# Attention by pairs of heads, with the score matmuls of two heads alternating between the halves of the array

**Trace summary.** How to read it: one execution, slowest core, us unless ns; L and a number is a source line. 1 busy time by engine, 2 the same in 40 slices (tenths; PEclk the granted TensorE clock), 3 DMA queues, 4 the chain that set the end, 5 groups by cost and what they waited for, 6 DMA issues and landing times.

```text
span 646.6 us, 9466 instructions
## 1 busy us (share of the span) xinstructions
PE 608.3 (94%) x3522; PEld 569.7 (88%) x3522; DVE 416.0 (64%) x806; ACT 273.1 (42%) x466; POOL 183.3 (28%) x185
## 2 busy tenths in 40 slices
PE   2799999999699999999999999999979999999996
PEld 2799999999699989888899899988859999988884
DVE  5899996663686664988887864343488333445246
ACT  4332235332254345887624555522345333524102
POOL 4148888836079702434200100000020000000004
PEclk9799999999799998999999999999979999999999
DMA  9986566699974570000073545454331444362102
GB/s 229 384 192 120 101 132 127 132 230 225 228 171 130 105 121 6 1 0 2 1 163 98 99 131 153 131 164 121 98 67 32 139 126 124 119 211 89 43 0 97
DMA packets 106059, 78.23 MB, mean 121 GB/s; under 512 B 46041, under 2 KB 98884, under 8 KB 105632
## 3 DMA queue, kind: packets, MB, share of 16 engines
q1 hardware_dynamic: 95872, 62.21, 36.2%
q0 software_dynamic: 9936, 15.42, 12.6%
q10 hardware_dynamic: 208, 0.03, 0.0%
HBM read 70.68 MB, written 6.96 MB: 120 GB/s over the span
## 4 chain that ended last, share of the span: by engine, by line
PE 84%; DVE 6%; DMA 5%; ACT 3%; issue 1%; SPq 0%; DVEq 0%; ACTq 0%
PE ps L1128 26%; PE ps L1130 25%; PE ps L1129 25%; DMA raw<-in_L_gnn_wv_dram 4%; PE ps L1233 3%; PE ps L1386 1%; PE ps L1318 1%; DMA x_sb<-in_x_dram 1%; PE ps L1143 1%; DVE stats L763 1%; PE ps L1165 1%; DVE ps L750 1%; DVE b_lo L1042 1%; DVE x_sb L1052 1%; DVE ring_lo L759 1%
## 5 line engine op out<-in xcount | busy, mean ns | idle before, releaser
L1128 PE MATMUL ps<-a_hi,ring_hi 128*128 128x384 f32 (+1 forms) x352 | 120.3, 342 | 1.0 <-DVE d_act L884 0.5
L1129 PE MATMUL ps<-a_hi,ring_lo 128*128 128x384 f32 (+1 forms) x352 | 118.8, 338 | 0.0
L1130 PE MATMUL ps<-a_lo,ring_hi 128*128 128x384 f32 (+1 forms) x352 | 118.8, 338 | 0.0
L757 DVE TENSOR_TENSOR ring_lo<-raw,ring_hi 128x1024 fp32r<-128x1024 f32 (+2 forms) x56 | 67.2, 1218 | 57.4 <-ACT ring_hi L489 57.3
L417 POOL DMA_INDIRECT cells<-rows,place x48 | 74.9, 1560 | 33.1 <-DVE rows L865 18.7
L489 ACT ACTIVATE ring_hi<-raw 128x1024 fp32r<-128x1024 f32 (+2 forms) x56 | 57.5, 1047 | 58.5 <-PE ps L1130 58.5
L750 DVE STREAM_TRANSPOSE ps<-raw 128x1024 f32<-128x1024 f32 x56 | 70.0, 1252 | 16.0 <-DMA raw<-in_L_gnn_wv_dram 13.4
L494 ACT ACTIVATE ring_hi<-ps 128x1024 fp32r<-128x1024 f32 x56 | 57.2, 1021 | 35.5 <-DVE ps L750 24.4
L1128 PE MATMUL ps<-b_hi,ring_hi 128*128 128x384 f32 x192 | 65.8, 343 | 6.3 <-DVE ring_lo L759 6.3
L759 DVE TENSOR_TENSOR ring_lo<-ps,ring_hi 128x1024 fp32r<-128x1024 f32 x56 | 67.4, 1204 | 5.4 <-ACT ring_hi L494 5.3
L1128 PEld LDWEIGHTS ps<-a_hi,ring_hi 128*128 128x128 f32 (+1 forms) x352 | 67.1, 190 | 1.6 <-DVE ring_lo L759 0.8
(11 more groups left out here) (214 smaller groups left out, 1293.1 us busy)
## 6 DMA issues: line engine op xcount, KB each, us to landing
raw<-in_L_gnn_W_dram SPq DMA_DIRECT2D x22, 512.0 KB
raw<-in_L_gnn_W_self_dram SPq DMA_DIRECT2D x16, 512.0 KB
raw<-in_L_gnn_W_neigh_dram SPq DMA_DIRECT2D x16, 512.0 KB
cells<-d_act POOLq DMA_DIRECT2D x3, 1729.5 KB, 10.3
raw<-in_L_gnn_wq_dram SPq DMA_DIRECT2D x32, 128.0 KB
raw<-in_L_gnn_wiq_dram SPq DMA_DIRECT2D x32, 128.0 KB
raw<-in_L_gnn_wk_dram SPq DMA_DIRECT2D x32, 128.0 KB
raw<-in_L_gnn_wik_dram SPq DMA_DIRECT2D x32, 128.0 KB
```

The source lines that it names most:

```text
L757: eng.tensor_tensor(d, r, as32(h), ALU.subtract).then_inc(w_lo, 1)
L1128: eng.matmul(out_, l[0], r[0], start=first, stop=False)
L1129: eng.matmul(out_, l[1], r[0], start=False, stop=False)
L1130: return eng.matmul(out_, l[0], r[1], start=False, stop=last)
```

**Timings so far.**

- time, median of 3 runs: 648.48 us (647.18 to 650.0)
- profiled execution: its time, and the span of its trace: 648.4 us, 646.6 us
- mean granted TensorE clock: 0.981 of full speed
- TensorE busy (PE): 608.3 us, 94%
- VectorE (DVE): 416.0 us, 64%
- ScalarE (ACT): 273.1 us, 42%
- GpSimd (POOL): 183.3 us, 28%
- chain that ended last, by engine: PE 84%, DVE 6%, DMA 5%, ACT 3%
- attention stage in the trace: first transpose of probabilities at 253.4 us, last at 316.7 us

**Reference program.**

```python
q2 = (q @ wiq.T + biq).reshape(N, H, D).transpose(1, 0, 2)   # N=384, H=16, D=64
k2 = (k @ wik.T + bik).reshape(N, H, D).transpose(1, 0, 2)
v2 = (v @ wiv.T + biv).reshape(N, H, D).transpose(1, 0, 2)
scores = jnp.einsum('hnd,hmd->hnm', q2, k2) * scale + mask[None]
attn = jax.nn.softmax(scores, axis=-1)
out = jnp.einsum('hnm,hmd->hnd', attn, v2)
out = out.transpose(1, 0, 2).reshape(N, OUT_F)
return out @ wo.T + bo
```

**Patch.** Heads are processed by pairs. A score block is one tile of rows for both heads: six matmuls, alternating between the two heads (partitions 0 to 63 and 64 to 127), each head into its own bank, with two sets of two banks. VectorE computes the negated scores and their minimum in one step, so the separate negation goes. Four tiles of probabilities are kept instead of three. The reciprocals are taken for a pair at once. Both heads' products with v go to one bank; ScalarE copies out the even head, VectorE the odd head, each with its bias, in float32, and GpSimd makes the hi and the lo part for the pair. Scores of pair 0 are woven into the v projection, the blocks of pair 1 stand around the first transposes, and those of pair g + 2 are spread over round g.

```diff
@@ -39,7 +39,7 @@
     SCALE = float(D) ** -0.5
     HALF = F // BANK
     SLOTS = 4
-    AHEAD = 3
+    AHEAD = 4
     CELL = 3
     CHAINS = 3
     GU = BANK // P
...
@@ -119,7 +118,9 @@
         m_t = [t[:, 0:MT * N].rearrange("p (k n) -> p k n", n=N) for t in (c_act, d_act)]
         stage_i = mask[0:G, :, :].rearrange("p t n -> p (t n)").bitcast(I32)
         stage = wedge[0:G, :, :].rearrange("p t n -> p (t n)")
-        prob_tiles = [tmp[:, j * NT * N:(j + 1) * NT * N] for j in range(2)] + [prob_own[:, :]]
+        prob_tiles = [tmp[:, j * NT * N:(j + 1) * NT * N] for j in range(2)] + [prob_own[:, :],
+                                                                                      cells_own[:, 0:NT * N]]
+        heads_out = [tmp[:, 2 * NT * N + j * N:2 * NT * N + (j + 1) * N] for j in range(2)]
 
         code = [wedge[:, 2, P + j * G:P + (j + 1) * G] for j in range(2)]
         blank = d_act[:, 0:(N * N + P) // P * CELL]
...
@@ -454,11 +456,27 @@
                 eng.tensor_tensor(away, away, t2, ALU.add).then_inc(mask_ready, 1)
                 eng.wait_ge(mask_ready, t + 1)
 
-            for h in range(H):
+            def scale_probs(h):
                 for t in range(NT):
-                    eng.wait_ge(rinv_ready, h + 1)
+                    eng.wait_ge(rinv_ready, h // 2 + 1)
                     eng.tensor_scalar(prob(h, t), prob(h, t), stat(rinv, h, t), 1.0, ALU.mult,
                                       ALU.mult).then_inc(p_ready, 1)
+
+            def split_heads(g):
+                eng.wait_ge(o_even, g + 1)
+                eng.wait_ge(o_odd, g + 1)
+                eng.tensor_copy(q2[0][:, g, :], heads_out[g % 2]).then_inc(o_hi, 1)
+                eng.wait_ge(o_hi, g + 1)
+                eng.tensor_tensor(q2[1][:, g, :], heads_out[g % 2], as32(q2[0][:, g, :]),
+                                  ALU.subtract).then_inc(o_lo, 1)
+
+            for g in range(H // 2):
+                scale_probs(2 * g)
+                scale_probs(2 * g + 1)
+                if g >= 2:
+                    split_heads(g - 2)
+            split_heads(H // 2 - 2)
+            split_heads(H // 2 - 1)
 
             eng.wait_ge(deg_up, 1)
             for t in range(NT):
@@ -599,34 +617,46 @@
                     eng.wait_ge(w_used, 5 * KT + 2 * i + 2)
                 eng.activation(v_n[0][:, t, i * PAIR:(i + 1) * PAIR], pair_out(i, t), ACT.Copy).then_inc(v_hi, 1)
 
-            def exps(h):
-                for t in range(NT):
-                    eng.wait_ge(nmx_ready, h + 1)
-                    eng.activation(prob(h, t), prob(h, t), ACT.Exp, bias=stat(nmx, h, t),
-                                   accum_out=stat(rs, h, t)).then_inc(exp_done, 1)
+            def exp_of(g, t, p):
+                h = 2 * g + p
+                eng.wait_ge(sc_read, 2 * NT * g + 2 * t + p + 1)
+                eng.activation(prob(h, t), prob(h, t), ACT.Exp, bias=stat(nmx, h, t), scale=-1.0,
+                               accum_out=stat(rs, h, t)).then_inc(exp_done, 1)
 
             def probs_hi(h, par):
                 for j in range(NT):
                     eng.wait_ge(pt_up, h * NT + j + 1)
-                    eng.activation(b_t[0][:, par * NT + j, :], ps[:, 3 + j, 0:N], ACT.Copy).then_inc(pt_hi, 1)
-
-            def heads_hi(h, pair, par):
-                r = slice(D * par, D * par + D)
-                eng.wait_ge(pv_up, h + 1)
-                b = ROWS["iv"] + pair
-                eng.activation(q2[0][r, bass.ds(pair, 1), :], ps[r, 6 + par:7 + par, 0:N],
-                               ACT.Identity, bias=bias[r, b:b + 1]).then_inc(o_hi, 1)
+                    eng.activation(b_t[0][:, par * NT + j, :], ps[:, 4 + j, 0:N], ACT.Copy).then_inc(pt_hi, 1)
+
+            def even_out(g):
+                eng.wait_ge(pv_up, 2 * g + 1)
+                if g >= 2:
+                    eng.wait_ge(o_lo, g - 1)
+                b = ROWS["iv"] + g
+                eng.activation(heads_out[g % 2][0:D, :], ps[0:D, 7, 0:N], ACT.Identity,
+                               bias=bias[0:D, b:b + 1]).then_inc(o_even, 1)
 
             for L in range(len(TURNED)):
                 if L == 6:
-                    for h in range(H):
-                        if h:
-                            heads_hi(h - 1, (h - 1) // 2, (h - 1) % 2)
-                        if h + 1 < H:
-                            probs_hi(h + 1, (h + 1) % 2)
-                        if h + AHEAD < H:
-                            exps(h + AHEAD)
-                    heads_hi(H - 1, (H - 1) // 2, (H - 1) % 2)
+                    for t in range(NT):
+                        if t == 1:
+                            probs_hi(0, 0)
+                        for p in range(2):
+                            exp_of(1, t, p)
+                    for g in range(H // 2):
+                        probs_hi(2 * g + 1, 1)
+                        if g + 2 < H // 2:
+                            exp_of(g + 2, 0, 0)
+                            exp_of(g + 2, 0, 1)
+                        even_out(g)
+                        if g + 2 < H // 2:
+                            exp_of(g + 2, 1, 0)
+                        if g + 1 < H // 2:
+                            probs_hi(2 * g + 2, 0)
+                        if g + 2 < H // 2:
+                            exp_of(g + 2, 1, 1)
+                            exp_of(g + 2, 2, 0)
+                            exp_of(g + 2, 2, 1)
                 if L == 2:
                     softplus_steps()
                 if L == 3:
@@ -660,9 +690,8 @@
                             for t in range(NT):
                                 v_out_hi(i, t)
                                 if i == PAIRS - 1:
-                                    if t == NT - 1:
-                                        probs_hi(0, 0)
-                                    exps(t)
+                                    exp_of(0, t, 0)
+                                    exp_of(0, t, 1)
 
             def relu_tile(n, o, u, dst, rows=P):
 
@@ -884,46 +913,52 @@
                 eng.scalar_tensor_tensor(lo, src_, bias[:, bass.ds(o + BIAS_COL[L], 1)], as32(hi), ALU.add,
                                          ALU.subtract).then_inc(acc_free, 1)
 
-            def mask_scores(h):
-                for t in range(NT):
-                    eng.wait_ge(sc_up, h * NT + t + 1)
-                    eng.tensor_tensor_reduce(prob(h, t), ps[:, t, 0:N], mask[:, t, :], SCALE, FAR, ALU.add, ALU.max,
-                                             stat(mx, h, t)).then_inc(sc_read, 1)
-                eng.wait_ge(sc_read, h * NT + NT)
-                eng.tensor_scalar(stat(nmx, h), stat(mx, h), -1.0, None, ALU.mult).then_inc(nmx_ready, 1)
-
-            def row_sums(h):
-                eng.wait_ge(exp_done, h * NT + NT)
-                eng.reciprocal(stat(rinv, h), stat(rs, h)).then_inc(rinv_ready, 1)
+            def mask_block(g, t):
+                bank = 2 * ((NT * g + t) % 2)
+                for p in range(2):
+                    h = 2 * g + p
+                    eng.wait_ge(sc_up, 2 * NT * g + 2 * t + p + 1)
+                    eng.tensor_tensor_reduce(prob(h, t), ps[:, bank + p, 0:N], mask[:, t, :], -SCALE, -FAR, ALU.add, ALU.min,
+                                             stat(nmx, h, t)).then_inc(sc_read, 1)
+
+            def row_sums(g):
+                eng.wait_ge(exp_done, 2 * NT * (g + 1))
+                c = 2 * g % AHEAD * NT
+                eng.reciprocal(rinv[:, c:c + 2 * NT], rs[:, c:c + 2 * NT]).then_inc(rinv_ready, 1)
 
             def probs_lo(h, par):
                 for j in range(NT):
                     eng.wait_ge(pt_hi, h * NT + j + 1)
-                    eng.tensor_tensor(b_t[1][:, par * NT + j, :], ps[:, 3 + j, 0:N],
+                    eng.tensor_tensor(b_t[1][:, par * NT + j, :], ps[:, 4 + j, 0:N],
                                       as32(b_t[0][:, par * NT + j, :]), ALU.subtract).then_inc(pt_lo, 1)
 
-            def heads_lo(h, pair, par):
-                r = slice(D * par, D * par + D)
-                eng.wait_ge(o_hi, h + 1)
-                b = ROWS["iv"] + pair
-                eng.scalar_tensor_tensor(q2[1][r, bass.ds(pair, 1), :], ps[r, 6 + par:7 + par, 0:N],
-                                         bias[r, b:b + 1], as32(q2[0][r, bass.ds(pair, 1), :]), ALU.add,
-                                         ALU.subtract).then_inc(o_lo, 1)
+            def odd_out(g):
+                eng.wait_ge(pv_up, 2 * g + 2)
+                if g >= 2:
+                    eng.wait_ge(o_lo, g - 1)
+                b = ROWS["iv"] + g
+                eng.tensor_scalar(heads_out[g % 2][D:P, :], ps[D:P, 7, 0:N], bias[D:P, b:b + 1], None,
+                                  ALU.add).then_inc(o_odd, 1)
 
             for L in range(len(TURNED)):
                 if L == 6:
-                    row_sums(1)
+                    mask_block(1, 0)
+                    row_sums(0)
+                    mask_block(1, 1)
                     probs_lo(0, 0)
```

(86 more changed lines are left out.)

**Effect.** The edit cost 0.51% of the run time.

| | before | after |
|---|---|---|
| time, median of 13 runs each | 647.54 us (644.99 to 651.52) | 651.64 us (648.22 to 655.07) |
| ratio after to before | | 1.0051, 95% interval 1.0028 to 1.0074 |
| profiled execution: its time, span | 648.4 us, 646.6 us | 648.22 us, 646.1 us |
| PE busy | 608.3 us | 601.4 us |
| DVE, ACT, POOL busy | 416.0, 273.1, 183.3 us | 405.9, 267.9, 195.0 us |

The kernel became slower by 0.5%, about 3.3 us by the ratio, although every engine but GpSimd has less to do. The profiled execution of after is the fastest of its 13 runs, and before ran a part of its v projection (242.9 to 246.3 us) at a granted clock of 0.50, after did not; so the two spans hide the difference, and the stage has to be compared by itself.

A forecast was written before the change was run, and what follows sets the result against it. The prediction took TensorE to bound the attention stage. Its terms, -9.6 (overlap) + 1.5 (block starts) + 2.5 (start wait) + 1.6 (end) = -4.0 us, led to 644.5 us, range 638 to 653.

The forecast's parts named there:

- the halves overlap: Attention scores: matmuls on opposite array halves run together, a block taking 0.65 us instead of 1.05, saving 9.6 us.
- a slow start of 0.19 more: Each score block begins with a slower first matmul, 0.19 us extra; 24 starts instead of 16 give back 1.5 us.
- Its upper bound of 0.75: Score block: longest time if the halves overlap, about 0.75 us, as weight loads still follow each other.
- that VectorE and ScalarE would just keep up: Attention rounds: near 6.7 and 6.9 us of work per pair against a TensorE period near 8, so no loss added.
- the start: Start of the attention stage: head 0 waits for a whole pair's sums, about 4 us, 1.6 covered, 2.5 lost.
- the end: End of the attention stage: readout, copy and subtraction, and head 15 waiting for the one output bank, 1.6 us lost.
- the way to "slower" that it named: Attention scores: halves do not overlap, nothing is saved, starts and waits alone give 654 us; chance of slower 0.22.

**Why the prediction was wrong.**

**The cause.** The change took about 11 us of score work off TensorE and opened about 13 us of waits and low clock in the attention stage: about 4 at its start, 6 to 7 in its rounds (a round is the work on one pair of heads) and 2 at its end; up to 1.4 of low clock behind that came on top. With three things mended and everything else of the change kept (the next pair's reciprocal taken earlier, pair 0 finished one v tile earlier, the last pair split by ScalarE and VectorE as before) the kernel took 644.16 us against 651.64, ratio to the kernel before 0.9934 instead of 1.0051. So the slowdown was in the waits that the new order opened, not in the paired scores. A good part of it came by way of TensorE's clock: the mean granted clock was 0.981 before (31 runs), 0.978 after and 0.984 with the three edits. Span times the share not granted, an estimate that also counts low clock while TensorE waits, gives 12.0, 14.2 and 10.4 us: 2.2 of the 3.3 us lost and 3.8 of the 7.5 won back. The low clock behind the first gap of the stage was there in all five traces that keep the changed kernel's start (the changed kernel and four edits of it), and in neither of the two in which pair 0 is finished earlier. Why the clock differs elsewhere from run to run stays open; before had 3.4 us of it in its v projection.

**Right: the halves overlap, and a block of six matmuls becomes short.** The forecast was 0.65 us and a slow start of 0.19 more, 0.84 in all; measured are 0.73 from its start to the next work. Its upper bound of 0.75 took the weight loads to follow each other; in the trace two of them run at a time as well. Before, 16 heads at 1.77 made 28.3 us; 24 blocks at 0.73 make 17.5: 10.8 us saved, where the forecast had 9.6 - 1.5 = 8.1. With all scores on one half, a block took 1.24 to 1.27 us and a steady round 9.4 instead of 8.55. The Trainium skill (TensorEngine Tiling (Array Packing), Key Properties) states that different tiles execute weight loads and matmuls in parallel; the trace agrees, with two starts at a time, of weight loads and of matmuls, and the 0.73 against 1.24 us.

**Wrong, the decisive step: that VectorE and ScalarE would just keep up.** The forecast compared the busy time of each engine per pair of heads (6.7 and 6.9 us) with a period of TensorE near 8, and set nothing for waits inside the rounds. The busy times were about right: 6.60 and 6.53 us in a round of 8.55. But TensorE alone needs 7.84 us for a round, seen where no wait came between (the first free round of the kernel with the reciprocal taken earlier), and the round took 0.7 more. VectorE works in the order written, and there the reciprocal stood behind the odd head's lo parts, which wait for the transposes, which wait for the products, which wait for the transposes behind the scaling by the last reciprocal. Its sums had been ready 1.8 us earlier (the last exponential ended at 289.08 us, the reciprocal ran at 290.89). From the first product with v to that of head 14, TensorE had 50.8 us to do (17 blocks at 0.73, 14 heads of transposes at 1.14 and 14 products at 1.6), and 57.6 passed. That is 6 to 7 us of waiting, as the same three figures give 0.2 us too little for the free round; before, TensorE was busy throughout this stretch. Moving only that reciprocal ahead took 2 us off it, not 7 (the kernel took 649.37 us): the rounds went to 8.48, held in the main by a second ring, the one output bank whose odd head VectorE reads last. That second ring is still in the kernel that took 644.16 us. What a second output bank would give was not tried.

**Mis-sized: the start.** The forecast lost 2.5 us to head 0 waiting for the sums of the whole pair. From the last v tile to the first product, 10.0 us passed against 5.6 before. The work in it is 5.9 us after (five blocks and the transposes of two heads) and 5.6 before, so about 4.1 were lost. The wait itself, 4.1 less 1.7, was near the forecast; the missing part is the clock, for which the forecast had no term: behind that gap it fell to half for 3.4 us, 1.7 us of work. With pair 0 finished one v tile earlier the distance was 6.6 us (with one block less in it), the clock did not fall, and the kernel took 647.87 us; but the next round took back 1.4 us.

**Nearly right: the end.** Forecast 1.6, measured 2.1 (from the product of head 14 to the projection 6.9 us instead of 4.8), and, in this profile, the projection's first 3.3 us at a clock of 0.51 where before had 1.00, 1.4 us more. With the old split for the last pair the 2 us were gone from the trace; the kernel took 650.65 us, 1.0 less, which the noise covers. The low clock was gone too, but it was also absent in two kernels that kept the whole gap.

**The sum.** 10.8 saved, against 6 to 7 + 4.1 + 2.1 lost and up to 1.4 for the clock at the end: 1.4 to 3.8 us slower. The ratio of 1.0051 is 3.3 us. The stage alone shows 4.6 us more (74.4 against 69.8), as 2.1 of the 10.8 were saved ahead of it, in the v projection. The forecast was -4.0, and the way to "slower" that it named, halves that do not overlap, is not what happened.

**What to carry to other kernels.**

When a change shortens the work of the engine that bounds a stage, compare not only the busy times of the others with the new round: follow one item through the work of each engine in the order written, and add up the ring from a result back to itself, bank readouts and reciprocals included. A wait for several items at once (sums of a pair, one output bank for two heads) has nothing to cover it at the ends of a stage; here that was 4.1 us, of which 1.7 was low clock, and 2.1. Let an engine make what another one waits for as soon as its inputs are there. One such move, an earlier start of the first pair and the old split of the last one turned +0.5% into -0.7% here. And look at the granted clock of many runs beside the trace of one: here it carried about half of what the edits gained.

**What the runs showed of the hardware.**

- Matmuls on the two halves start two by two even when the three of one half are written ahead of the three of the other: the grouped block took 0.73 us, the same as the alternating one, with starts at 276.15, 276.43 and 276.61 us, two each. The Trainium skill (TensorE: Matmul & The Clock Gate, The mechanism) has matmuls strictly in order, without reordering. The starts of this run are not in the order written; whether the chip or the building of the program brings them together was not separated, so the run does not settle that rule.
- The low clock behind a gap does not come each time. Behind the same 2.5 us gap at the end of the stage the granted clock was 0.51 in the changed kernel and 1.00 in the one with grouped blocks; of the five traces with this gap three had it at 0.50 there, two of them only 0.8 and 1.5 us after TensorE had started again. Behind the gap of 1.4 us (before, and the old split of the last pair) it was 1.00 in all three. With all scores on one half it stayed at 0.50 for 23.9 us, of which TensorE was busy for 23.8.
- GpSimd took 0.50 to 0.51 us to copy 128x384 into the rounded type and 0.99 to 1.02 us for the subtraction of the same size (L468, L470); scaling one such tile took 0.585.
